# Key bias of a fused attention and feed-forward kernel: written into the M banks by VectorE (key tiles 0 and 1) and ScalarE (2 and 3) ahead of the projection, in place of a bias matmul

## The chip, the cores and the metric

One Trainium2 chip, one of its cores. The metric is the device time of one execution in microseconds (us); lower is better. The kernel before has a median of 607.3 us over three runs (607.04 to 607.37).

## The reference

The input x is 8 x 1024 x 256 in float32. The reference is a linear-attention layer and a feed-forward layer, each with a residual and a plain layer norm behind it:

```
q = elu(x Wq' + bq) + 1;  k = elu(x Wk' + bk) + 1;  v = x Wv' + bv     (16 heads of 16)
attn = (q (k' v)) / (q . sum(k) + 1e-6);  x1 = norm(x + attn Wo' + bo)
h = norm(x1) * g1 + c1;  h = gelu(h T(w1)' + b1);  h = norm(h) * g2 + c2
out = norm(x1 + h T(w2)' + b2)          T: weights rounded to -1, 0, 1 times a scale
```

What matters here is `bk`, the bias of the keys: 256 numbers, one for each key column, the same for every token. In the kernel the bias that is added is `bk + 1`, and the keys are `max(exp(min(k, 0)), k + 1)`.

## The kernel before

**Tiling.** The 8192 tokens are 16 halves of 512 tokens (half of a batch's sequence), and a half is 4 tiles of 128 tokens. The state `k' v` of a sequence needs both its halves, so queries, keys and values of half n + 2 are made while half n is finished. Halves 0 and 1 are written out, halves 2 to 11 run in a loop of 5 laps with two halves each, 12 and 13 are written out, and 14 and 15 have an order of their own (L816 to L874). Halves 0 to 13 are "near": they project for half n + 2.

**Precision.** Activations and the weights of the attention are split in a high and a low part (`xt_hi`, `xt_lo`, `wkv_hi`, `wkv_lo`), so a product is three matmuls of 128 contraction rows for each of the two chunks of E.

**PSUM.** Eight banks: three T banks (attention sums, transposes, output projection), two M banks (keys with values, and the rows of the second feed-forward matmul), two F banks, and `state`. Each kind is handed out in a fixed round: `Uses.take()` gives the number of a use and its bank, and every engine counts the same uses. A writer waits until the use before the last in its bank has been drained (`t_drained`, `m_drained`).

**Keys and values.** `project_kv` (L563) fills an M bank with 128 x 512: six matmuls of 512 columns (keys in columns 0 to 255, values in the rest), then one of 256 columns at L576, which multiplies a matrix of ones by `bk_parts`, whose rows 0 and 1 hold the high and the low part of `bk + 1`. ScalarE's `keys_values` (L896) copies the values to `v_sb`, then makes the exponentials of the keys; VectorE's `make_k` (L1064) takes the maximum into `k_sb` and counts up `m_drained`.

**The order of a half h >= 2**, written out by hand for each engine:

- TensorE, `half` (L741): first query chunk of h + 2 (L558); `project_kv(0)`; `attend` tiles 0 and 1 (L601); `feed_2` of half h - 2, tile 3 (16 matmuls, L658); `attend` tiles 2 and 3; `project_kv(1)`; transposes of `attn` (L534); second query chunk; one transpose of the GELU output of half h - 1; `project_o` (L613); three more such transposes; `project_kv(2)` and `(3)`; `sum_state` (L587); `turn_z` (L545); `feed_2(h-1, 0)`; `sum_state`; then the eight `feed_1` chunks (L637) with `feed_2(h-1, 1)` behind chunk 1 and `feed_2(h-1, 2)` behind chunk 3, and a transpose of the GELU output of h behind each of the chunks 4 to 7 (`turn_gelu(h, 0, 0)` to `(h, 0, 3)`).
- VectorE, `half` (L1351): `make_attn` of tiles 0 and 1 (L1099, L1103, L1106); `make_k(0)`; `make_y2(h-2, 3)` (L1172); `make_attn` of tiles 2 and 3; `make_q(0)` (L1061); the low parts of the turned `attn` (L1051); `make_k(1)`; `gelu_stats` (L1114); `y1_rows` (L1133, L1137), and so on; at the end the loop over eight `make_g_lo` (L1195), with `make_y2(h-1, 0)` to `(h-1, 2)`, `x_lo` (L1217) and four `gelu_stats(0, t)` among them.
- ScalarE, `half` (L957): `exps_q(0)`, `keys_values(0)`, `hi_parts` of the turned `attn` (L883), `keys_values(1)`, `exps_q(1)`, `keys_values(2)` and `(3)`, then `hi_parts` of the turned z and the eight GELUs (L912) with their high parts (L917).

GpSimd makes the powers, the row updates of `x1_e` (L428, L463, L473) and of `x_bo` (L390), and the normalised output; SyncE starts the DMAs.

Of the kernel before, what the change touches and what calls it, by code (L numbers as in the profile page):

```python
# [28 lines left out]
ALU = mybir.AluOpType  # L29
# [39 lines left out]
def block_kernel(nc, x, x_turned, wq, wkv, wo, w1, w2, vectors, bk, bv, bo, b2, out):  # L69
# [53 lines left out]
    with ExitStack() as ctx:  # L123
# [42 lines left out]
        bk_last = sb("bk_last", [2, E])  # L166
# [5 lines left out]
        ce_rows = sb("ce_rows", [2, E])  # L172
# [68 lines left out]
        bk_row = y2[0:2, 1, NT - 1, :]  # L241
        w1_raw = g[:, 0:4, :].rearrange("p a s -> p (a s)")
# [29 lines left out]
        exp_k_made = sem("exp_k_made")  # L272
        state_summed = sem("state_summed")
# [36 lines left out]
        def _(sp):  # L310
# [18 lines left out]
            load_x(Half(1))  # L329
            sp.wait_ge(xt_made, 2)  # L330
# [197 lines left out]
        def _(pe):  # L528
# [48 lines left out]

            def sum_state(h, kv_drained, tiles=range(NT)):

                if h.par == 0 and h.n >= 2 and 0 in tiles:  # L580
                    pe.wait_ge(kv_made, (h.n // 2) * 2 * EC + 2 * EC * h.lap)
                pe.wait_ge(m_drained, kv_drained)
                for t in tiles:
                    for c in range(EC):
                        first = h.par == 0 and t == 0
                        last = h.par == 1 and t == NT - 1
                        mm = pe.matmul(state[:, c * AW:c * AW + P + 1], k_sb[:, t, c * P:c * P + P],  # L587
                                       v_sb[:, t, c, 0:P + 1], start=first and c == 0, stop=last,
                                       skip_group_check=True)
                if h.par == 1 and NT - 1 in tiles:  # L590
                    mm.then_inc(state_summed, 1)
# [140 lines left out]
            def spread_rows(tu):  # L732

                u, bank = tu.take()
                pe.wait_ge(t_drained, u)
                pe.wait_ge(prep, PREP_PICK)
                for i in range(2):
                    mm = pe.matmul(T[bank][:, i * E:i * E + E], pick[:, i], ce_rows[:], start=True, stop=True)
                mm.then_inc(t_filled, 1)

            def half(h):  # L741
                tu, mu, fu = t_uses(h), m_uses(h), f_uses(h)
                near, late = h.n < NH - 2, h.n >= 1
                if near:
                    pe.wait_ge(xt_made, h.at(1, 3))
                    project_q(h.ahead(2), 0, fu)
                    project_kv(0, mu)
# [4 lines left out]
                if h.n >= 2:  # L752
                    feed_2(h.ahead(-2), NT - 1, mu)
# [3 lines left out]
                if near and h.n >= 1:  # L757
                    project_kv(1, mu)
                if near:
                    first_keys_drained = mu.first + mu.k  # L760
# [17 lines left out]
                if near:  # L778
                    for t in range(2, NT):
                        project_kv(t, mu)  # L780
                    kv_drained = mu.first + mu.k
# [96 lines left out]
        def _(act):  # L878
# [27 lines left out]

            def make_gelu(h, j, fu):
                u, bank = fu.take()
                act.wait_ge(f_filled, u + 1)
                if h.n >= 1 and j % 4 == 0:  # L910
                    act.wait_ge(g_lo_made, h.ahead(-1).at(HC, j + 4))
                act.activation(g[:, j], F[bank][:], ACT.Gelu, scale=step[:, 0:1],  # L912
                               bias=b1_all[:, j:j + 1]).then_inc(gelu_made, 1)
# [43 lines left out]
            def half(h):  # L957
# [4 lines left out]
                if near:  # L962
                    exps_q(h.ahead(2), 0, fu)
                    keys_values(h.ahead(2), 0, mu)
                if h.n >= 2:
                    mu.take()
# [3 lines left out]
                if near:  # L970
                    keys_values(h.ahead(2), 1, mu)
                    exps_q(h.ahead(2), 1, fu)
                    keys_values(h.ahead(2), 2, mu)
                    keys_values(h.ahead(2), 3, mu)
# [12 lines left out]
                make_g_hi(h, HC - 1)  # L987
                if h.n < NH - 3:
                    act.activation(table[:, 1:2], ones[:, 0:1], ACT.Exp)
# [54 lines left out]
        def _(dve):  # L1044
# [19 lines left out]
            def make_k(h, t, mu):  # L1064

                _, bank = mu.take()
                dve.wait_ge(exp_k_made, h.at(NT, t + 1))
                dve.tensor_tensor(k_sb[:, t], exp_k[:, t % 2], M[bank][:, 0:E], ALU.max).then_inc(m_drained, 1)

# [167 lines left out]
            done(dve.tensor_scalar(bk_last[:], bk_row, ident[0:2, 1:2], None, ALU.mult))  # L1237
            done(dve.tensor_tensor(row_sign[:], ident[0:2, 0:1], ident[0:2, 1:2], ALU.subtract))
            settled()
            done(dve.scalar_tensor_tensor(bk_parts[0:2, :], f32(bk_parts[0:2, :]), row_sign[:], bk_last[:], ALU.mult,  # L1240
# [96 lines left out]
            def make_ce_rows(tu):  # L1337
                u, bank = tu.take()
                dve.wait_ge(t_filled, u + 1)
                dve.tensor_copy(ce_rows[:], T[bank][0:2, 0:E]).then_inc(t_drained, 1)  # L1340
# [10 lines left out]
            def half(h):  # L1351
# [3 lines left out]
                if near:  # L1355
                    make_k(h.ahead(2), 0, mu)
                if h.n >= 2:
                    make_y2(h.ahead(-2), NT - 1, mu)
                make_attn(h, tu, 2)
                if near:  # L1360
                    make_q(h.ahead(2), 0, fu)
# [32 lines left out]
                if h.n == 0:  # L1394
                    x_lo(h.ahead(3), xt_hi, xt_lo)
                for j in range(HC):
# [8 lines left out]
                    if late and j in FEED_2_AFTER:  # L1405
                        t = 1 + FEED_2_AFTER.index(j)
                        make_y2(h.ahead(-1), t, mu)
                    if j == 2 and 1 <= h.n < NH - 3:
# [174 lines left out]
```

## Time and profile before

| | us |
|---|---|
| median of 3 runs | 607.3 |
| the profiled execution | 607.25 |
| its span, first to last instruction | 605.5 |
| around the span | 1.75 |
| TensorE busy | 591.7 (98%) |
| VectorE busy | 520.8 (86%) |
| GpSimd busy | 401.4 (66%) |
| ScalarE busy | 385.5 (64%) |

How to read it: PE is TensorE's matmul, PEld its weight load, DVE is VectorE, ACT ScalarE, POOL GpSimd. Times are from the start of the span. A matmul's duration includes its way through the array, and consecutive ones overlap, so what a matmul costs the engine is the distance from its start to the next start. VectorE's rows overlap a little too: one starts up to 0.08 us before the row ahead of it ends, where it does not wait for it.

### The profile page before, as it was taken

What the parts mean: (1) busy time and instruction counts of PE and PEld (TensorE: products, weight loads), DVE (VectorE), ACT (ScalarE), POOL (GpSimd) and SP (SyncE); (2) the same over time, 40 slices, a digit from 0 to 9 for tenths busy, and PEclk for the clock granted to TensorE, in tenths of its full rate; (3) what the DMA queues carried; (4) which work ended last, traced back from release to release, by engine and by line L of the source; (5) the groups of instructions that cost most, each with busy time, mean ns of one, the idle gap of its engine ahead of it and who ended that gap; (6) DMA issues with size and microseconds to landing.
All of it is one profiled execution on the core that took longest, in us unless ns stands there. A gap on an engine that the chain in (4) does not pass through costs nothing.

```text
span 605.5 us, 12215 instructions
## 1 busy us (share of the span) xinstructions
PE 591.7 (98%) x3898; PEld 527.6 (87%) x3898; DVE 520.8 (86%) x1340; ACT 385.5 (64%) x660; POOL 401.4 (66%) x569
## 2 busy tenths in 40 slices
PE   9999999999999999999999999999999999999995
PEld 7886898989989898998989999898998989897785
DVE  4887889878988889878998789987898888888997
ACT  6747758574776847577684775757477584714661
POOL 1478249195783948669395775939578394898483
PEclk9999999999999999999999999999999999999999
DMA  8402010002002030100203011030200102000002
GB/s 317 141 23 69 2 36 36 35 2 88 18 11 93 0 104 0 69 35 0 104 0 104 0 56 48 0 104 0 94 10 16 56 1 71 0 36 2 35 1 106
DMA packets 8673, 29.09 MB, mean 48 GB/s; under 512 B 1090, under 2 KB 1732, under 8 KB 8388
## 3 DMA queue, kind: packets, MB, share of 16 engines
q1 hardware_dynamic: 8352, 28.45, 13.3%
q8 instruction: 16, 0.26, 0.2%
q10 hardware_dynamic: 292, 0.28, 0.1%
q14 instruction: 13, 0.11, 0.1%
HBM read 20.33 MB, written 8.39 MB: 47 GB/s over the span
## 4 chain that ended last, share of the span: by engine, by line
PE 83%; DVE 7%; POOL 4%; ACT 3%; issue 2%; DMA 1%; SPq 0%; POOLq 0%; DVEq 0%
PE F L637 17%; PE M L658 17%; PE M L572 12%; PE T L534 11%; PE T L613 7%; PE F L558 6%; PE state L587 4%; PE T L601 4%; PE T L545 2%; POOL g L402 1%; POOL g L399 1%; DVE g_lo L1195 1%; PE M L576 1%; DVE st L1114 1%; DMA attn<-in_wkv 1%
## 5 line engine op out<-in xcount | busy, mean ns | idle before, releaser
L912 ACT ACTIVATE g<-F,b_all,step 128x512 f32<-128x512 f32 x128 | 99.6, 778 | 51.4 <-PE F L637 51.0
L1195 DVE SCALAR_TENSOR_TENSOR g_lo<-g,vec,g_hi 128x512 fp32r<-128x512 f32 x128 | 113.5, 889 | 19.6 <-ACT g_hi L917 18.9
L658 PE MATMUL M<-w_t,g_hi 128*128 128x256 f32 x496 | 124.8, 289 | 1.2 <-DVE g_lo L1195 0.6
L658 PE MATMUL M<-w_t,g_lo 128*128 128x256 f32 x496 | 121.5, 281 | 0.0
L637 PE MATMUL F<-at_hi,w_t 128*128 128x512 f32 x240 | 100.2, 418 | 0.5 <-ACT g L912 0.5
L658 PEld LDWEIGHTS M<-w_t,g_hi 128*128 128x128 f32 x496 | 93.2, 188 | 3.4 <-DVE g_lo L1195 1.0
L637 PE MATMUL F<-at_lo,w_t 128*128 128x512 f32 x240 | 95.0, 396 | 0.0
L658 PEld LDWEIGHTS M<-w_t,g_lo 128*128 128x128 f32 x496 | 93.6, 189 | 1.2
L917 ACT ACTIVATE g_hi<-g,vec 128x512 fp32r<-128x512 f32 x128 | 89.8, 714 | 0.0
L1114 DVE BATCH_NORM_STATS2 st<-T 128x6 f32<-128x512 f32 x128 | 87.0, 686 | 1.1 <-PE T L534 1.1
L453 POOL TENSOR_TENSOR r<-var,minus_half 128x4 f32<-128x4 f32 x16 | 16.8, 1047 | 103.9 <-DVE var L1148 103.9
L390 POOL TENSOR_TENSOR x_bo<-x_bo,bo_all 128x256 f32<-128x256 f32 x64 | 69.8, 1122 | 17.1 <-DMA x_bo<-in_x 17.0
L534 PE MATMUL T<-ident,g 128*128 128x128 f32 x512 | 73.9, 274 | 0.7 <-DVE st L1114 0.5
L534 PEld LDWEIGHTS T<-ident,g 128*128 128x128 f32 x512 | 60.6, 141 | 14.8 <-issue 2.2
L899 ACT ACTIVATE v_sb<-M 128x256 f32<-128x256 f32 x64 | 24.4, 382 | 72.6 <-PE M L576 72.5
L428 POOL TENSOR_TENSOR x_e<-x_e,mean_rows 128x256 f32<-128x256 f32 x60 | 56.7, 956 | 0.0
L637 PEld LDWEIGHTS F<-at_hi,w_t 128*128 128x128 f32 x240 | 45.2, 188 | 8.4 <-ACT g L912 1.6
L411 POOL TENSOR_TENSOR r<-var,minus_half 128x4 f32<-128x4 f32 x16 | 16.6, 1036 | 52.9 <-DVE minus_mean L1124 52.9
L637 PEld LDWEIGHTS F<-at_lo,w_t 128*128 128x128 f32 x240 | 45.4, 189 | 6.9
L473 POOL TENSOR_TENSOR x_e<-x_e,e_all 128x256 f32<-128x256 f32 x64 | 47.0, 767 | 6.0 <-ACT x_e L1030 4.7
L883 ACT ACTIVATE at_hi<-T 128x512 fp32r<-128x512 f32 x30 | 16.3, 596 | 53.1 <-PE T L534 53.1
L463 POOL TENSOR_SCALAR x_e<-y,r,shift 128x256 f32<-128x256 f32 x60 | 44.8, 761 | 0.1
(192 smaller groups left out, 1476.9 us busy)
## 6 DMA issues: line engine op xcount, KB each, us to landing
x_bo<-in_x SPq DMA_DIRECT2D x16, 512.0 KB, 3.3
xt_raw<-in_x_turned SPq DMA_DIRECT2D x15, 512.0 KB, 3.7
out<-y SPq DMA_DIRECT2D x15, 512.0 KB, 2.9
g<-in_w SPq DMA_DIRECT2D x2, 1024.0 KB, 9.2
xt_raw<-in_x_turned SPq DMA_DIRECT2D x2, 256.0 KB, 3.7
attn<-in_wkv SPq DMA_DIRECT2D x1, 512.0 KB, 5.3
y<-in_wq ACTq DMA_DIRECT2D x1, 256.0 KB, 3.7
y<-in_wo SPq DMA_DIRECT2D x1, 256.0 KB, 10.8
```

The lines of the kernel that those rows point to most:

```text
L390: rows = pool.tensor_tensor(x_bo[:, h.par, t], x_bo[:, h.par, t], bo_all[:], ALU.add)
L428: pool.tensor_tensor(x1_e[:, h.par, t - 1], x1_e[:, h.par, t - 1], mean_rows[:, (t - 1) % 2], ALU.add).then_inc(x1_c_made, 1)
L463: pool.tensor_scalar(x1_e[:, h.par, t], y1[:, t], r1[:, 0, t:t + 1], shift1[:, t:t + 1], ALU.mult, ALU.add).then_inc(x1_made, 1)
L473: pool.tensor_tensor(x1_e[:, h.par, t], x1_e[:, h.par, t], e_all[:], ALU.add).then_inc(x1_e_made, 1)
L534: mm = pe.transpose(T[bank][:, at * P:at * P + P], src, ident[:])
L572: pe.matmul(M[bank][:], xt[:, ec, t * P:t * P + P], w[:, ec], start=(k == 0), stop=False)
L637: mm = pe.matmul(F[bank][:], w1_t[:, ec, j * P:j * P + P], part[:, ec], start=(k == 0), stop=(k == 2 * EC - 1))
L658: mm = pe.matmul(rows[:, 0:E], part[:, h.par, j, t * P:t * P + P], w2_t[:, j], start=(j == 0 and part is g_hi), stop=(j == HC - 1 and part ...
L912: act.activation(g[:, j], F[bank][:], ACT.Gelu, scale=step[:, 0:1], bias=b1_all[:, j:j + 1]).then_inc(gelu_made, 1)
L917: act.activation(g_hi[:, h.par, j], g[:, j], ACT.Identity, scale=vcol("g2", j)).then_inc(g_hi_made, 1)
L1114: dve.bn_stats(st2[:, t, part], T[bank][:]).then_inc(t_drained, 1)
L1195: dve.scalar_tensor_tensor(g_lo[:, h.par, j], g[:, j], vcol("g2", j), f32(g_hi[:, h.par, j]), ALU.mult, ALU.subtract).then_inc(g_lo_made, 1)
```

## The change

Only the 12 near halves from half 2 on are touched (`h.n >= 2` and `near`). The bias matmul at L576 is left out there. Instead, a tile `seed` of 128 x 512 holds `bk + 1` in each partition (columns 0 to 255) and zeros (256 to 511), and is written into the M bank before the six matmuls, which all accumulate (`start=False`). VectorE writes it for key tile 0, behind `make_y2(h-1, 2)` of the half before, and for key tile 1, behind `make_y2(h-2, 3)`; ScalarE writes it for tiles 2 and 3, ahead of `keys_values(1)` and of `keys_values(2)`. Each writer waits for the drain of the bank's use before. The order changes with it: TensorE does `feed_2(h-2, 3)` where `project_kv(0)` was, tile 0 of the keys goes between the two pairs of `attend`, and VectorE's `make_k(0)` goes behind the second `make_attn`. `seed` is loaded by one more DMA in the setup and finished by VectorE in half 0; `bk_last` and `ce_rows` move into rows of `y2`.

```diff
+        seed = sb("seed", [P, 2 * E])
+        bk_last = y2[0:2, 1, 1, :]
+        ce_rows = y2[0:2, 1, 0, :]
...
+            sp.dma_start(seed[:, 0:E], bk.rearrange("(a e) -> a e", a=1).to_broadcast([P, E])).then_inc(bk_all_loaded, 16)
...
+            def project_seeded_kv(h, t, mu):
+                _, bank = mu.take()
+                pe.wait_ge(m_seeded[t // 2], h.ahead(-4).at(2, t % 2 + 1))
+                k = 0
+                for xt, w in ((xt_hi, wkv_hi), (xt_lo, wkv_hi), (xt_hi, wkv_lo)):
+                    for ec in range(EC):
+                        mm = pe.matmul(M[bank][:], xt[:, ec, t * P:t * P + P], w[:, ec], start=False,
+                                       stop=(k == 3 * EC - 1), skip_group_check=True)
+                        k += 1
+                mm.then_inc(m_filled, 1)
...
     # TensorE, half(h)
                     project_q(h.ahead(2), 0, fu)
+                if h.n >= 2:
+                    feed_2(h.ahead(-2), NT - 1, mu)
+                else:
                     project_kv(0, mu)
                 attend(h, 0, tu)
                 attend(h, 1, tu)
                 if h.n == 0:
                     project_kv(1, mu)
-                if h.n >= 2:
-                    feed_2(h.ahead(-2), NT - 1, mu)
+                elif near and h.n >= 2:
+                    project_seeded_kv(h.ahead(2), 0, mu)
                 attend(h, 2, tu)
                 attend(h, 3, tu)
-                if near and h.n >= 1:
+                if h.n == 1:
                     project_kv(1, mu)
+                elif near and h.n >= 2:
+                    project_seeded_kv(h.ahead(2), 1, mu)
...
                     for t in range(2, NT):
-                        project_kv(t, mu)
+                        if h.n < 2:
+                            project_kv(t, mu)
+                        else:
+                            project_seeded_kv(h.ahead(2), t, mu)
...
     # ScalarE
+            def seed_keys(h, t):
+                u, bank = m_uses(h).ahead(1 + t)
+                act.wait_ge(m_drained, u - 1)
+                act.activation(M[bank][:], seed[:], ACT.Identity).then_inc(m_seeded[1], 1)
...
                 if near:
+                    if h.n >= 2:
+                        seed_keys(h, 2)
                     keys_values(h.ahead(2), 1, mu)
                     exps_q(h.ahead(2), 1, fu)
+                    if h.n >= 2:
+                        seed_keys(h, 3)
                     keys_values(h.ahead(2), 2, mu)
...
+                if h.n == 1:
+                    act.wait_ge(seed_made, 2)
...
     # VectorE
+            def seed_keys(h, t):
+                u, bank = m_uses(h).ahead(1 + t)
+                dve.wait_ge(m_drained, u - 1)
+                dve.tensor_copy(M[bank][:], seed[:]).then_inc(m_seeded[0], 1)
...
                 make_attn(h, tu, 0)
-                if near:
+                if h.n < 2:
                     make_k(h.ahead(2), 0, mu)
-                if h.n >= 2:
+                else:
                     make_y2(h.ahead(-2), NT - 1, mu)
+                    if near:
+                        seed_keys(h, 1)
                 make_attn(h, tu, 2)
                 if near:
+                    if h.n >= 2:
+                        make_k(h.ahead(2), 0, mu)
                     make_q(h.ahead(2), 0, fu)
...
                 if h.n == 0:
                     x_lo(h.ahead(3), xt_hi, xt_lo)
+                    dve.wait_ge(bk_all_loaded, 16)
+                    dve.tensor_scalar(seed[:, 0:E], seed[:, 0:E], 1.0, None, ALU.add).then_inc(seed_made, 1)
+                    dve.memset(seed[:, E:2 * E], 0.0).then_inc(seed_made, 1)
...
                         make_y2(h.ahead(-1), t, mu)
+                        if t == 2 and h.n < NH - 3:
+                            seed_keys(h.ahead(1), 0)
```

## Rows read from the trace of the kernel before

**Rows 1.** The page: engines' busy time, and the chain that ended last, by engine

```profile
PE 591.7 (98%) x3898; PEld 527.6 (87%) x3898; DVE 520.8 (86%) x1340; ACT 385.5 (64%) x660; POOL 401.4 (66%) x569
PE 83%; DVE 7%; POOL 4%; ACT 3%; issue 2%; DMA 1%; SPq 0%; POOLq 0%; DVEq 0%
```

**Rows 2.** Windows, half 7: length, then busy PE, PEld, DVE, ACT, POOL; clock, DMA

```profile
278.10:314.04 35.94, 35.94 (x244) 32.42 (x242) 33.14 (x85) 24.12 (x42) 24.95 (x36) 1.00 0.12 44
```

**Rows 3.** Timeline of PE, start of half 7: start us, length us, what

```profile
277.75 0.60 PE L534 MATMUL T<-ident,g 128*128 128x128 f32 x4
278.10 0.48 PE L558 MATMUL F<-xt_hi,wq_hi 128*128 128x512 f32 x1
...
279.59 0.62 PE L572 MATMUL M<-wkv_hi,xt_hi 128*128 128x512 f32 x2
...
281.09 1.09 PE L601 MATMUL T<-kv,q_t 128*128 128x136 f32 x8
283.93 1.09 PE L601 MATMUL T<-kv,q_t 128*128 128x136 f32 x8
284.77 0.72 PE L572 MATMUL M<-wkv_hi,xt_hi 128*128 128x512 f32 x2
...
286.25 0.28 PE L576 MATMUL M<-bk_parts,ones_r 128*128 128x256 f32 x1
286.37 1.04 PE L534 MATMUL T<-ident,attn 128*128 128x128 f32 x8
...
289.06 0.39 PE L613 MATMUL T<-wo_hi,at_hi 128*128 128x256 f32 x1
```

**Rows 4.** Timeline of DVE, end of half 6 and start of half 7

```profile
276.26 0.47 DVE L1172 SCALAR_TENSOR_TENSOR y<-M,r_step,x_e 128x256 f32<-128x256 f32 x1
276.65 0.68 DVE L1114 BATCH_NORM_STATS2 st<-T 128x6 f32<-128x512 f32 x1
...
282.29 0.24 DVE L1099 TENSOR_SCALAR den<-T 128x16 f32<-128x16 f32 x2
...
282.77 0.75 DVE L1106 TENSOR_TENSOR attn<-T,inv_den 128x256 f32<-128x256 f32 x2
...
284.16 0.48 DVE L1172 SCALAR_TENSOR_TENSOR y<-M,r_step,x_e 128x256 f32<-128x256 f32 x1
```

**Rows 5.** Timeline of DVE, half 7, from the low parts of attn on

```profile
287.64 1.29 DVE L1051 TENSOR_TENSOR at_lo<-T,at_hi 128x512 fp32r<-128x512 f32 x2 [0.80 <-ACT at_hi L883]
289.21 0.42 DVE L1068 TENSOR_TENSOR k_sb<-exp_k,M 128x256 f32<-128x256 f32 x1 [0.29 <-ACT exp_k L905]
...
290.79 0.69 DVE L1133 TENSOR_TENSOR y<-T,x_bo 128x512 f32<-128x512 f32 x1 [0.55 <-PE T L613]
291.52 0.75 DVE L1137 BATCH_NORM_STATS2 st<-y 128x6 f32<-128x256 f32 x2
```

**Rows 6.** Copies and one-tensor operations of VectorE, by line: ns min/median/max

```profile
L1345 DVE COPY c_all<-T x1: 415/415/415, 58.8 to 58.8; 128x256 f32<-128x256 f32 x1
...
L1260 DVE TENSOR_SCALAR g<-g x1: 1211/1211/1211, 28.9 to 28.9; 128x2048 f32<-128x2048 f32 x1
```

**Rows 7.** Timeline of ACT, half 6: a GELU and a plain scaling of 512 columns

```profile
270.72 0.71 ACT L917 ACTIVATE g_hi<-g,vec 128x512 fp32r<-128x512 f32 x1
271.33 0.77 ACT L912 ACTIVATE g<-F,b_all,step 128x512 f32<-128x512 f32 x1
```

**Rows 8.** Timeline of PE, half 6, around the transposes of z

```profile
261.45 1.04 PE L545 MATMUL T<-ident,z 128*128 128x128 f32 x8
262.24 0.36 PE L658 MATMUL M<-w_t,g_hi 128*128 128x256 f32 x1
```

**Rows 9.** Timeline of DVE, half 6, the third statistics of the GELU output's second part

```profile
260.93 0.69 DVE L1114 BATCH_NORM_STATS2 st<-T 128x6 f32<-128x512 f32 x1
```

**Rows 10.** VectorE beside GpSimd, by line: ns min/median/max over the whole run

```profile
L1195 DVE SCALAR_TENSOR_TENSOR g_lo<-g,vec,g_hi x128: 726/881/1307, 55.9 to 588.1; 128x512 fp32r<-128x512 f32 x128
...
L1172 DVE SCALAR_TENSOR_TENSOR y<-M,r_step,x_e x62: 470/473/485, 89.1 to 597.0; 128x256 f32<-128x256 f32 x62
```

More of the change, by code:

```diff
@@ L165, in block_kernel @@
         bk_parts = sb("bk_parts", [P, E], F32R)
-        bk_last = sb("bk_last", [2, E])
+        seed = sb("seed", [P, 2 * E])
         row_sign = sb("row_sign", [2, 1])
@@ L171, in block_kernel @@
         b1_all = sb("b1_all", [P, HC])
-        ce_rows = sb("ce_rows", [2, E])
         pick = sb("pick", [2, 2, P])
@@ L272, in block_kernel @@
         exp_k_made = sem("exp_k_made")
+        bk_all_loaded = sem("bk_all_loaded")
+        seed_made = sem("seed_made")
+        m_seeded = [sem("m_seeded_dve"), sem("m_seeded_act")]
         state_summed = sem("state_summed")
@@ L737, in spread_rows @@
                 for i in range(2):
-                    mm = pe.matmul(T[bank][:, i * E:i * E + E], pick[:, i], ce_rows[:], start=True, stop=True)
+                    mm = pe.matmul(T[bank][:, i * E:i * E + E], pick[:, i], ce_rows, start=True, stop=True)
                 mm.then_inc(t_filled, 1)
@@ L963, in half @@
                     exps_q(h.ahead(2), 0, fu)
+                    if h.n >= 2:
+                        mu.take()
                     keys_values(h.ahead(2), 0, mu)
-                if h.n >= 2:
-                    mu.take()
                 hi_parts(a_hi_made, at_hi, tu)
@@ L1236, in _ @@
             done(dve.tensor_copy(bk_parts[0:2, :], bk_row))
-            done(dve.tensor_scalar(bk_last[:], bk_row, ident[0:2, 1:2], None, ALU.mult))
+            done(dve.tensor_scalar(bk_last, bk_row, ident[0:2, 1:2], None, ALU.mult))
             done(dve.tensor_tensor(row_sign[:], ident[0:2, 0:1], ident[0:2, 1:2], ALU.subtract))
             settled()
-            done(dve.scalar_tensor_tensor(bk_parts[0:2, :], f32(bk_parts[0:2, :]), row_sign[:], bk_last[:], ALU.mult,
+            done(dve.scalar_tensor_tensor(bk_parts[0:2, :], f32(bk_parts[0:2, :]), row_sign[:], bk_last, ALU.mult,
                                           ALU.add))
@@ L1339, in make_ce_rows @@
                 dve.wait_ge(t_filled, u + 1)
-                dve.tensor_copy(ce_rows[:], T[bank][0:2, 0:E]).then_inc(t_drained, 1)
+                dve.tensor_copy(ce_rows, T[bank][0:2, 0:E]).then_inc(t_drained, 1)
             def make_ce(tu):
@@ L1354, in half @@
                 make_attn(h, tu, 0)
-                if near:
+                if h.n < 2:
                     make_k(h.ahead(2), 0, mu)
-                if h.n >= 2:
+                else:
                     make_y2(h.ahead(-2), NT - 1, mu)
+                    if near:
+                        seed_keys(h, 1)
                 make_attn(h, tu, 2)
                 if near:
+                    if h.n >= 2:
+                        make_k(h.ahead(2), 0, mu)
                     make_q(h.ahead(2), 0, fu)
```

## The prediction

> **What bounds the kernel now.** I read the page first, then the windows of single halves, then the timelines of TensorE and VectorE side by side. TensorE is busy for 98% of the span and holds 83% of the chain that ended last [rows 1]. A half takes 35.94 us and TensorE is busy in all of them, at the full granted clock, 2.4 GHz [rows 2]. So every matmul taken away from a half shortens it, as long as TensorE does not begin to wait. VectorE is busy 33.14 us of the same half: 2.8 us are free over the whole of it, but not where this change needs them. From the start of the statistics at 276.65 to the end of the attention pair at 283.52 (282.77 + 0.75), VectorE's timeline has fourteen instructions and no idle time between them [rows 4]; it runs behind TensorE there, and TensorE does not notice because each bank it wants has just come free. The question is how much of that distance is left.
>
> **What is removed.** The bias matmul shows 0.28 us, but the transposes behind it start 0.12 us after it [rows 3], and that is its price: 4 x 0.12 = 0.48 us a half, at most 12 x 0.48 = 5.8 us in the 12 halves touched. The swaps of TensorE's blocks keep the number of changes between long and short matmuls, so I price the order itself at nothing.
>
> **What a seed costs VectorE.** The trace has no copy from SBUF into PSUM. Lower bound: the one-tensor operation within SBUF, 2048 columns in 1.21 us, two columns a cycle, which for 512 would be about 0.45 us [rows 6]. Upper: the slowest `g_lo` of the same width, 1.31 us [rows 10]. I take the nearest rows, those of VectorE that touch PSUM: a copy of 256 columns out of PSUM takes 0.415 us [rows 6], statistics over 512 columns 0.68 us [rows 4]. The difference, some 0.27 us for 256 columns, is one column a cycle. So a seed lasts 0.68 us and the next operation starts 0.60 us behind it. The seed also waits for VectorE's own y2. An operation that does not wait starts 0.08 us before the one ahead ends (276.26 + 0.47 = 276.73, next start 276.65) [rows 4]; one that waits for it starts 0.04 us after (290.79 + 0.69 = 291.48, next 291.52) [rows 5]. That is 0.12 us more, so 0.72 us a seed.
>
> The Trainium skill (VectorE: DVE Perf Modes, "What auto-detection actually checks") gives float32 its two-element mode only where the single source and the destination are both in SBUF. By that rule the seed goes at one element a cycle; by the SBUF row alone it would be at two, which is the second rival below. No copy into PSUM is in this trace.
>
> **Seed 0 (key tile 0).** It stands behind the y2 that ends at 276.73, so the statistics of 276.65 start at 277.37 and end at 278.05. TensorE's fourth transpose of that stage, `turn_gelu(h, 0, 3)`, started at 277.75 [rows 3] and needs that T bank. From VectorE's end to TensorE's matmul it takes 0.13 us (low parts end at 287.64 + 1.29 = 288.93 [rows 5], matmul at 289.06 [rows 3]), so it starts at 278.18: TensorE waits 0.43 us. This is not added below, since the same late VectorE holds it again, for longer, at the next place.
>
> **Seed 1 (key tile 1).** `make_attn` of tiles 0 and 1 starts at 282.29 + 0.72 = 283.01 and ends at 284.24. The k of tile 0 is gone from here, so y2 follows at 284.16 and ends at 284.64 (in the old half `make_k` stood between, and y2 started at the same 284.16 [rows 4]: removing it pays for the later start). The seed runs from 284.68 to 285.36, and the projection of tile 1 can start at 285.49. TensorE gets there at 285.1: 278.10 + 0.43, + 1.49 queries, + 1.92 (16 x 0.12) `feed_2`, + 0.84 attends, + 1.48 tile 0, + 0.84 attends [rows 3]. So it waits 0.4 us more, and starts 0.72 us later than the 284.77 of before. Without its bias matmul the turn of `attn` comes at 285.49 + 1.48 = 286.97, **0.60 us later** than 286.37. VectorE's second attention pair (from 285.28, 1.23 us as the first) ends at 286.51 and does not hold it.
>
> **ScalarE's seeds.** Seed 2 stands ahead of `keys_values(1)`. ScalarE's own writes into PSUM are not in the trace either. A scaling of 512 columns within SBUF holds it for 0.61 us (270.72 to 271.33), a GELU for 0.68 (0.77 less the same overlap) [rows 7]; I take the scaling, which is the same kind of operation, with 0.5 and 0.68 us as ends (no cost, and +0.13 us, in what follows). `make_k(1)` waits for ScalarE already (0.29 us), so it comes 0.61 us later; VectorE then had 0.55 us free ahead of `y1` [rows 5]. So `y1` is 0.06 us late, and the transposes of TensorE that wait for its bank with it: **+0.06 us**. Seed 3 falls where ScalarE has nothing until the projection of tile 2; I price it at nothing (0.61 us if that cover went).
>
> **Tiles 2 and 3** save 0.24 us, but TensorE then comes earlier to a VectorE that does not. In the transposes of z the second bank starts about 0.4 us behind 261.45 [rows 8], at 261.87, and needs statistics that end at 261.62 [rows 9], plus 0.13 us: 0.12 us of room. With the half 0.24 us shorter, 0.12 us are lost again. I keep **-0.14 us**. Behind that, `feed_1`, GELU, `g_lo` and `y2(h-1, 2)` follow TensorE as before, so the cycle closes and each half repeats it.
>
> **Setup.** One 128 KB load behind the others on SyncE's queue, a 256-column addition and a memset in half 0, where VectorE waits for ScalarE before its first `g_lo`: nothing, at worst 0.6 us once.
>
> **Sum.** +0.60 + 0.06 - 0.14 = +0.52 us a half (12 halves): +6.2 us, rounded down to +6 as the last of these places may hold a little less. 607.25 + 6.0 = 613.2 us; the profiled execution is 0.05 us from the median of 607.3, so this stands for the median too. By the same sum every 0.1 us in the price of a VectorE seed is worth 0.2 us a half, as there are two on the path: 2.4 us in all. The change breaks even at a seed of 0.68 - 0.26 = 0.42 us.
>
> **The rivals.** A measurement of this kernel can tell a change from none from about 0.2%, 1.2 us.
>
> 1. *TensorE keeps its gain: faster.* Place: the two banks at 277.75 and 284.77. It decides if VectorE reaches the seeds with 0.7 us to spare, because it catches up ahead of them (its `g_lo` vary from 0.73 to 1.31 us [rows 10], and a later start may meet a quieter GpSimd). Then 4 x 0.12 x 12 = 5.8 us go: 601.5 us. Against it: no idle time in 6.9 us of VectorE [rows 4]. Chance 0.10.
> 2. *The seed is cheap.* At two columns a cycle it lasts 0.45 us, 0.23 less than taken: 0.52 - 0.46 = +0.06 us a half, 608.0 us, and down to 606 with nothing lost on ScalarE's path and in the transposes of z. For it: the SBUF row [rows 6]. Against: every row with PSUM. Chance 0.12, half of it below 606.1.
> 3. *The seed is dear.* It reads SBUF while GpSimd does, and stretches as `g_lo` does, from 0.73 to a median of 0.88: +0.15 a seed, +0.30 a half, 616.9 us; beyond 618 if by more. Against: y2, with one operand in SBUF and one in PSUM, stays at 0.47 to 0.485 us [rows 10]. Chance 0.10.
> 4. *A wash.* The stalls are half of what I make them, or the order frees something that I do not see (`make_k(0)` no longer waits 0.3 us for its exponential): within 1.2 us of 607.3. Chance 0.06.
>
> **How the numbers follow.** The forecast, 613.2 us with a range of its own from 609 to 615.5, has 0.62. Faster by over 0.2%: 0.10 and 0.06 of rival 2, 0.16. Within: 0.06 and 0.06, 0.12. Slower: 0.62 and 0.10, 0.72. The range of 8 in 10 reaches from 605.0, which takes in rival 2 and leaves out rival 1, to 616.5, which leaves out the dearer half of rival 3.
>
> **What would show it.** In the changed profile: COPY rows on VectorE, 128x512 from `seed` to M, 24 of them, at 0.68 us; 24 on ScalarE; TensorE no longer busy in the whole of a half, with waits of the transposes for `st` (about 0.4 us a half) and of the seeded projection for the seed (about 0.4 us); a half of about 36.45 us. Wrong would be: a seed under 0.5 us, idle time on VectorE ahead of `den`, or TensorE still busy in all of a half of 35.5 us.

## The result and the profile after

The changed kernel has a median of **615.08 us** (three runs, 614.74 to 615.16) against 607.30 for the kernel before: a ratio of 1.0127, with a 95% interval of 1.0114 to 1.0141. It is slower, by 7.8 us, and the forecast of 613.2 is 1.9 us below it. The profiled execution took 615.16 us.

The page after, first lines of the engines and the head of the chain (they answer to [rows 1]):

```profile
span 613.1 us, 12185 instructions
...
PE 593.9 (97%) x3850; PEld 522.1 (85%) x3850; DVE 535.6 (87%) x1366; ACT 399.0 (65%) x684; POOL 399.5 (65%) x569
...
PE 67%; DVE 15%; issue 7%; ACT 4%; POOL 4%; DMA 1%; DVEq 0%; SPq 0%; POOLq 0%; ACTq 0%
```

TensorE held 83% of the chain before and holds 67% now; VectorE has 15% of it. The seeds are there as described, in the list of the tile `seed` (ns least, median, most; first and last start):

```profile
L1111 DVE COPY M<-seed x24: 694/695/696, 97.2 to 507.5; 128x512 f32<-128x512 f32 x24
...
L936 ACT ACTIVATE M<-seed x24: 582/596/610, 109.8 to 514.2; 128x512 f32<-128x512 f32 x24
```

Two halves in windows from the first query matmul of one to that of the next, PE busy alone (as [rows 2], where 35.94 of 35.94 us were busy):

```profile
282.25:318.88 36.63, 36.23 (x239) 1.00 0.12 43
318.88:355.31 36.43, 36.08 (x238) 1.00 0.13 43
```

A half takes 36.4 to 36.6 us, and TensorE stands still in it. Where, the waits over the whole span say (us in total, times, longest). They are idle times between two rows, and a row of PE reaches beyond the time that it holds the engine, so the waits below are worked out from starts. Before, the transposes waited for `st` once, 0.5 us, and there was no seed to wait for:

```profile
PEld T L539 <- DVE st L1157: 7.7, 10, 0.8
...
PE T L539 <- DVE st L1157: 4.9, 13, 0.6
...
PEld M L590 <- DVE M L1111: 3.5, 12, 0.9
```

Now half 7 on TensorE's timeline, which answers to [rows 3] (start, us, then the line and the tiles):

```profile
281.13 0.39 PE L654 MATMUL F<-at_lo,w_t 128*128 128x512 f32 x1
281.84 0.66 PE L539 MATMUL T<-ident,g 128*128 128x128 f32 x4 [0.32 <-DVE st L1157]
282.25 0.48 PE L563 MATMUL F<-xt_hi,wq_hi 128*128 128x512 f32 x1
...
285.66 1.09 PE L618 MATMUL T<-kv,q_t 128*128 128x136 f32 x8
286.50 0.72 PE L590 MATMUL M<-wkv_hi,xt_hi 128*128 128x512 f32 x2
...
287.98 1.09 PE L618 MATMUL T<-kv,q_t 128*128 128x136 f32 x8
289.09 0.74 PE L590 MATMUL M<-wkv_hi,xt_hi 128*128 128x512 f32 x2
...
290.60 1.04 PE L539 MATMUL T<-ident,attn 128*128 128x128 f32 x8
```

There are two places. The transposes would have started 0.23 us behind 281.13, at 281.36, and start at 281.84: 0.48 us of wait, and the next matmul comes 0.41 us behind them instead of the 0.35 of [rows 3] (278.10 - 277.75), so this place costs 0.54 us. And the projection of key tile 1: the attends cost 0.84 us (285.66 to 286.50) where nothing is waited for, and 1.11 us (287.98 to 289.09) ahead of seed 1: 0.27 us, and 0.03 us more behind the restart (290.60 - 289.09 = 1.51 instead of 287.98 - 286.50 = 1.48). The projection of tile 0 waits for nothing.

The same stretch on VectorE, which answers to [rows 4]:

```profile
279.99 0.47 DVE L1215 SCALAR_TENSOR_TENSOR y<-M,r_step,x_e 128x256 f32<-128x256 f32 x1
280.49 0.69 DVE L1111 COPY M<-seed 128x512 f32<-128x512 f32 x1
281.10 0.69 DVE L1157 BATCH_NORM_STATS2 st<-T 128x6 f32<-128x512 f32 x1
281.70 0.73 DVE L1238 SCALAR_TENSOR_TENSOR g_lo<-g,vec,g_hi 128x512 fp32r<-128x512 f32 x1
...
286.47 0.16 DVE L1142 TENSOR_SCALAR den<-T 128x16 f32<-128x16 f32 x1
286.79 0.17 DVE L1142 TENSOR_SCALAR den<-T 128x16 f32<-128x16 f32 x1 [0.16 <-PE T L618]
...
287.83 0.48 DVE L1215 SCALAR_TENSOR_TENSOR y<-M,r_step,x_e 128x256 f32<-128x256 f32 x1
288.34 0.69 DVE L1111 COPY M<-seed 128x512 f32<-128x512 f32 x1
```

The seed stands 0.50 us behind the start of its own `y2`, the statistics 0.61 us behind the seed. But look at `den`: VectorE waits there 0.16 us **for TensorE**. From there on VectorE is no longer late in this half. The prediction had named idle time on VectorE ahead of `den` as a sign that it would be wrong.

### The profile page after: what moved, and what is told of

It reads as the page before. It is cut to its first block, busy times and chain, and to the rows that moved or that the text cites. A ratio compares the mean times of both kernels' runs of the same rounds, so it can differ in the third digit from the quotient of the medians.

```text
span 613.1 us, 12185 instructions
## 1 busy us (share of the span) xinstructions
PE 593.9 (97%) x3850; PEld 522.1 (85%) x3850; DVE 535.6 (87%) x1366; ACT 399.0 (65%) x684; POOL 399.5 (65%) x569
## 4 chain that ended last, share of the span: by engine, by line
PE 67%; DVE 15%; issue 7%; ACT 4%; POOL 4%; DMA 1%; DVEq 0%; SPq 0%; POOLq 0%; ACTq 0%
PE M L675 15%; PE M L590 10%; PE F L654 10%; PE T L539 8%; PE T L630 7%; PE F L563 6%; PE state L604 4%; PE T L618 3%; DVE g_lo L1238 3%; DVE st L1157 3%; PE T L550 2%; DVE y L1215 2%; ACT g_hi L948 2%; DVE xt_lo L1260 2%; POOL g L407 1%
## 5 line engine op out<-in xcount | busy, mean ns | idle before, releaser
L478 POOL TENSOR_TENSOR x_e<-x_e,e_all 128x256 f32<-128x256 f32 x64 | 50.4, 818 | 6.0 <-ACT x_e L1067 4.7
L468 POOL TENSOR_SCALAR x_e<-y,r,shift 128x256 f32<-128x256 f32 x60 | 45.5, 770 | 0.1
```

The source lines that it names most:

```text
L468: pool.tensor_scalar(x1_e[:, h.par, t], y1[:, t], r1[:, 0, t:t + 1], shift1[:, t:t + 1], ALU.mult, ALU.add).then_inc(x1_made, 1)
L478: pool.tensor_tensor(x1_e[:, h.par, t], x1_e[:, h.par, t], e_all[:], ALU.add).then_inc(x1_e_made, 1)
```

## The experiments

All edits are to the changed kernel unless said otherwise. "In the loop" is the distance from one `project_o` to the next in halves 3 to 11, read from TensorE's timeline; it was 35.92 to 35.94 us before and is 36.35 to 36.71 after. The kernel before was run beside each group and had 607.05, 607.14 or 607.17 us; ratios are to it.

**1. The order alone.** TensorE's and VectorE's new order is kept, no seed is written, every tile has its bias matmul.

```diff
                 elif near and h.n >= 2:
-                    project_seeded_kv(h.ahead(2), 0, mu)
+                    project_kv(0, mu)
...
-                    if near:
-                        seed_keys(h, 1)
...
-                        if t == 2 and h.n < NH - 3:
-                            seed_keys(h.ahead(1), 0)
```

> The new order of all engines, but no seeds: all four tiles keep their bias matmul. Theory A (the loss is the time of VectorE's two seeds on a path that has no slack; the order is free): within 1 us of before, 607.3 us, a half at 35.9 us. Rival B (the order itself loses, since only 4.8 us of TensorE work now cover the attention pairs and y2 instead of 6.8): 610 us or more, with waits of TensorE for attn.

Measured: 607.34 us, ratio 1.0004 (0.9994 to 1.0013), 35.93 to 35.97 us in the loop. The order costs nothing that can be told, as priced.

**2 to 4. Who writes seed 0 and seed 1.** In run 2 ScalarE writes seed 0, behind its last `make_g_hi`; in run 3 it writes seed 1, ahead of `keys_values(0)`; in run 4 both. VectorE keeps the other. (Here and in runs 7 to 9 each tile's seed has a semaphore of its own.)

```diff
                 make_g_hi(h, HC - 1)
...
+                if 1 <= h.n < NH - 3:
+                    seed_keys(h.ahead(1), 0)
```

```diff
                     if h.n >= 2:
                         mu.take()
+                        seed_keys(h, 1)
                     keys_values(h.ahead(2), 0, mu)
```

> Seed 0 moves to ScalarE, behind its last g_hi of the half before, where it has 1.9 us to spare further on; seed 1 stays on VectorE. Theory A: the T bank of turn_gelu(h,0,0) comes free in time again and only the wait for seed 1 is left, about 0.3 us; the turn of attn is 0.06 us late, 0.15 us come back behind it: 606.2 us (605 to 608). Rival C (each VectorE seed costs its own half of the loss wherever it stands): 611.2 us. Rival B: above 610.

> Seed 1 moves to ScalarE, ahead of keys_values(0); seed 0 stays on VectorE. Theory A: the wait of the fourth GELU transpose (about 0.5 us) stays, and the seed still comes behind a late y2, since ScalarE waits for it: 612.3 us (611 to 614). Rival C: 611.2 us. If seed 0 were harmless, near 606.

> Both seeds move to ScalarE, at the places of the two runs above, so VectorE writes no seed. Theory A: VectorE is back where it was; TensorE waits up to 0.2 us for seed 1, which stands behind y2: 605.0 us (603 to 606.5), faster than before. Rival B: above 610. If ScalarE's seeds delay its own exponentials and the high parts of attn: 607 or more.

| VectorE writes | us | ratio (95%) | in the loop |
|---|---|---|---|
| seeds 0 and 1 (the change) | 615.08 | 1.0127 (1.0114 to 1.0141) | 36.35 to 36.71 |
| seed 0 (run 3) | 613.99 | 1.0114 (1.0097 to 1.0131) | 36.26 to 36.62 |
| seed 1 (run 2) | 607.06 | 0.9999 (0.9989 to 1.0009) | 35.83 to 35.92 |
| none (run 4) | 605.99 | 0.9983 (0.9973 to 0.9992) | 35.74 to 35.83 |

All three lie in their expected ranges. Nearly all of the loss is seed 0: taking it off VectorE gives back 8.0 us (615.08 to 607.06, and 613.99 to 605.99 where seed 1 is off too), taking seed 1 off gives 1.1 us either way. The wait ahead of tile 1 keeps its size with seed 0 gone (run 2: attends at 284.62, projection at 285.73, 1.11 us as in the changed kernel).

**5. Seed 0 one instruction later.** VectorE writes it behind `gelu_stats(0, 0)` instead of ahead of it. VectorE does the same work; only the T bank is free earlier. The theory of the prediction, that one lateness of VectorE is seen at the T bank and again at seed 1, had to leave most of the loss in place.

```diff
                         gelu_stats(0, j - 4, tu)
+                        if j == 4 and late and h.n < NH - 3:
+                            seed_keys(h.ahead(1), 0)
...
-                        if t == 2 and h.n < NH - 3:
-                            seed_keys(h.ahead(1), 0)
```

> The changed kernel, with VectorE's seed 0 one instruction later, behind the statistics that free the T bank of the first GELU transpose. Theory D (both waits of TensorE are one lateness of VectorE, seen twice: freeing the T bank only moves the wait to seed 1): TensorE no longer waits for the statistics, but some 0.8 us for seed 1; 612.5 us (611 to 614). Rival E (the loss is the T bank: without seed 0 in front of those statistics the kernel is back where it was, as in the run that moved it to ScalarE): 607 us.

Measured: 608.10 us, ratio 1.0017 (1.0008 to 1.0027), 35.82 to 35.96 us in the loop. In the loop the theory fell. What is left of the loss is half 2, which is 1.41 us longer than before (more on it below). Half 7 on VectorE:

```profile
277.18 0.47 DVE L1215 SCALAR_TENSOR_TENSOR y<-M,r_step,x_e 128x256 f32<-128x256 f32 x1
277.58 0.68 DVE L1157 BATCH_NORM_STATS2 st<-T 128x6 f32<-128x512 f32 x1
278.18 0.67 DVE L1111 COPY M<-seed 128x512 f32<-128x512 f32 x1
278.77 0.74 DVE L1238 SCALAR_TENSOR_TENSOR g_lo<-g,vec,g_hi 128x512 fp32r<-128x512 f32 x1
...
280.04 0.73 DVE L1238 SCALAR_TENSOR_TENSOR g_lo<-g,vec,g_hi 128x512 fp32r<-128x512 f32 x1
...
281.30 0.73 DVE L1238 SCALAR_TENSOR_TENSOR g_lo<-g,vec,g_hi 128x512 fp32r<-128x512 f32 x1
...
282.56 0.82 DVE L1238 SCALAR_TENSOR_TENSOR g_lo<-g,vec,g_hi 128x512 fp32r<-128x512 f32 x1
283.29 0.33 DVE L1142 TENSOR_SCALAR den<-T 128x16 f32<-128x16 f32 x2
```

The transposes start at 278.56 with no wait. `den` is 283.29 - 278.56 = 4.73 us behind them; before it was 282.29 - 277.75 = 4.54 us [rows 3, 4]. The copy takes 0.6 us, yet VectorE is 0.19 us later; against run 2, where it writes no seed 0, it is 0.10 us later (283.18 - 278.55 = 4.63 us there). The rest comes back in the four `g_lo`: 0.74 + 0.73 + 0.73 + 0.82 = 3.02 us, where run 2 has 0.92 + 0.73 + 0.88 + 0.98 = 3.51 us in the same places. They now run beside another part of GpSimd's work:

```profile
274.99 3.56 POOL L395 TENSOR_TENSOR x_bo<-x_bo,bo_all 128x256 f32<-128x256 f32 x3
278.51 1.01 POOL L440 TENSOR_TENSOR r<-var,minus_half 128x4 f32<-128x4 f32 x1
...
280.07 3.73 POOL L468 TENSOR_SCALAR x_e<-y,r,shift 128x256 f32<-128x256 f32 x4
```

The first `g_lo` starts at 278.77, behind the long `x_bo` additions, instead of in their last part. Why the third and the fourth are short beside L468, which itself takes 3.73 us here, is not shown.

**6. A shorter seed.** VectorE seeds the 256 key columns only. It leaves out the zeros under the values, so those columns start from what the bank held.

```diff
-                dve.tensor_copy(M[bank][:], seed[:]).then_inc(m_seeded[0], 1)
+                dve.tensor_copy(M[bank][:, 0:E], seed[:, 0:E]).then_inc(m_seeded[0], 1)
```

> The changed kernel, but VectorE writes only columns 0 to 255 of its two seeds, so the value half of key tiles 0 and 1 is summed onto what the bank held, where it is accumulated (left out: the zeros under the values). A copy of 256 columns should last 0.43 us instead of 0.695. Theory A (every 0.1 us of a VectorE seed is worth 0.2 us a half as long as TensorE waits): both waits shrink to about 0.2 and 0, and the time falls to 607 us (606 to 608.5). If the loss came from the wait on its own y2 or from the order: above 611.

Measured: 608.97 us, ratio 1.0034 (1.0019 to 1.0048), above the 607 forecast and its range. The copy lasts 0.427 to 0.429 us in all 24. The wait at the T bank shrinks to 0.21 us in half 7, the one ahead of tile 1 is gone, and a small one shows that the longer ones had covered, of the turn of `attn` for VectorE's second pair, 0.05 us and as much for the restart in that half (its rows count idle weight loads):

```profile
PEld T L539 <- DVE st L1157: 5.0, 10, 0.5
PEld T L539 <- DVE attn L1149: 4.5, 13, 0.7
```

**7. Tiles 2 and 3 alone.** Only ScalarE seeds; tiles 0 and 1 keep the bias matmul in the new order.

```diff
                 elif near and h.n >= 2:
-                    project_seeded_kv(h.ahead(2), 0, mu)
+                    project_kv(0, mu)
...
-                    project_seeded_kv(h.ahead(2), 1, mu)
+                    project_kv(1, mu)
```

> ScalarE's part alone: tiles 2 and 3 are seeded by ScalarE, tiles 0 and 1 keep their bias matmul, in the new order. Theory A: 0.15 us a half are won (0.24 us of matmuls less what the transposes of z wait for): 605.5 us (604.7 to 606.3). If ScalarE's seed 2 makes y1 late, as 0.06 us a half was priced: 606.2.

Measured: 606.18 us, ratio 0.9983 (0.9974 to 0.9993), 35.81 to 35.86 us in the loop: 0.1 us a half of the 0.24 that two bias matmuls are worth, near the 0.14 kept in the prediction.

**8 and 9. No seed for tile 1.** Its bias matmul comes back, at 0.12 us, and VectorE no longer writes seed 1. In run 8 ScalarE writes seed 0, in run 9 VectorE does, at the later place of run 5.

```diff
                 elif near and h.n >= 2:
-                    project_seeded_kv(h.ahead(2), 1, mu)
+                    project_kv(1, mu)
...
-                    if near:
-                        seed_keys(h, 1)
```

> ScalarE seeds tiles 0, 2 and 3, tile 1 keeps its bias matmul, VectorE writes none. Nothing waits for a seed any more: 0.12 us more a half than with tiles 2 and 3 alone, 604.1 us (603 to 605.2), the fastest of the versions tried. If it is not below the version in which ScalarE seeds all four (605.99 us), the wait for seed 1 there cost nothing.

> VectorE writes seed 0 behind the statistics of the first GELU transpose, tile 1 keeps its bias matmul, ScalarE seeds tiles 2 and 3. Theory F (formed after the run with the later seed 0: a VectorE seed is free where no bank hangs on the instruction behind it, since the later g_lo fall into GpSimd's short operations and are shorter; what is left of that run's loss is the wait for seed 1): TensorE waits for nothing new, 604.6 us (604 to 605.6), the same as with ScalarE's seed 0. If VectorE's 0.6 us still cost something at the attention pair: 606 or more.

Run 8: **604.56 us**, ratio 0.9959 (0.9945 to 0.9973), 35.68 to 35.81 us in the loop: the fastest kernel of the study, 2.6 us under the one before. Run 9: 606.09 us, ratio 0.9982 (0.9972 to 0.9991), a miss of 1.5 us to the forecast of 604.6, and what its expectation gave for a cost at the attention pair (606 or more), though its loop is as fast (35.68 to 35.82 us). The difference is mostly half 2, whose `project_o` comes 36.86 us behind that of half 1, against 35.99 in run 8. There the late copy does hold TensorE, in the attends:

```profile
104.78 0.62 PE L618 MATMUL T<-kv,q_t 128*128 128x136 f32 x4
105.85 0.61 PE L618 MATMUL T<-kv,q_t 128*128 128x136 f32 x3 [0.44 <-DVE attn L1149]
```

**10. Seed 0 twice.** At the place of the change VectorE copies seed 0 again, behind a wait for its first copy: one more step of the same kind in front of the T bank's statistics.

```diff
                 dve.wait_ge(m_drained, u - 1)
+                if t == 0:
+                    dve.tensor_copy(M[bank][:], seed[:]).then_inc(once, 1)
+                    dve.wait_ge(once, h.ahead(-2).at(1, 1))
                 dve.tensor_copy(M[bank][:], seed[:]).then_inc(m_seeded[0], 1)
```

> The changed kernel with seed 0 written twice, one after the other, in its old place ahead of the statistics: 0.72 us more for VectorE a half (0.60 and 0.12 for the wait on itself). Theory F: it goes straight to TensorE by the T bank of turn_gelu(h,0,0), one for one, 12 x 0.72 = 8.6 us: 623.7 us (622 to 625). If VectorE made it good again in shorter g_lo before anything waited: below 620.

Measured: 625.44 us, ratio 1.0302 (1.0285 to 1.0319), 10.4 us over the change where 8.6 were expected, and above the range. The place of the transposes in half 7:

```profile
285.33 0.39 PE L655 MATMUL F<-at_lo,w_t 128*128 128x512 f32 x1
286.77 0.66 PE L540 MATMUL T<-ident,g 128*128 128x128 f32 x4 [1.05 <-DVE st L1161]
287.18 0.48 PE L564 MATMUL F<-xt_hi,wq_hi 128*128 128x512 f32 x1
```

286.77 - (285.33 + 0.23) = 1.21, and 0.06 for the restart: 1.27 us, 0.73 more than in the change, and the two copies start 0.73 us apart (284.70 and 285.43). In this half, what is put in front of that bank is paid by TensorE one for one. The other 1.6 us, beside 12 x 0.73 = 8.8, lie in single halves (3, 5, 11, 12 and 13 grow by 0.85 to 0.99 us, the rest by 0.67 to 0.74); beside them the weight loads of the transposes of the GELU output wait 3.3 us more for ScalarE in all (4.2 us, 0.9 in the change). Whether this is the cause was not tried.

**11 and 12. The loop written out.** In the changed kernel the place at the T bank costs more where the loop jumps back (below). Both kernels, the changed one and the one before, were run with halves 2 to 11 written out for all engines.

```diff
-            with pe.Fori(0, LAPS) as lap:
-                half(Half(2, lap))
-                half(Half(3, lap))
+            for n in range(2, 12):
+                half(Half(n))
```

> The changed kernel with its ten halves in the loop written out, no loop. Theory L (at the end of each of four laps TensorE comes out of the wait for the statistics and straight into the loop's branch, which costs 0.19 us, hidden before): 614.3 us (613.9 to 614.7), and no odd half longer than an even one by more than 0.08 us. If the odd halves stay 0.3 us longer, it is their extra work on VectorE (make_kv).

> The kernel before without its loop, the control for the run above: TensorE never runs dry at a lap's end there, so 607.1 us, within 0.3.

Measured: 616.55 us for the changed kernel (ratio 1.0153, 1.0136 to 1.0170) and 608.10 for the one before (1.0015, 1.0006 to 1.0025): both are slower written out, by 1.5 and 0.9 us, and both forecasts (614.3 and 607.1) missed. Counted from `project_o` to `project_o` it is the even halves whose stretch holds the loop's jump; the expectation counts from the first query matmul and calls them odd. The difference between odd and even goes from 0.3 to 0.08 us, as expected, but not because the long ones get shorter: the odd-numbered ones, 36.35 to 36.39 us in the loop, rise to 36.57 to 36.62 us, and the even ones stay at 36.67. The T bank again:

```profile
282.15 0.40 PE L652 MATMUL F<-at_lo,w_t 128*128 128x512 f32 x1
283.11 0.63 PE L537 MATMUL T<-ident,g 128*128 128x128 f32 x4 [0.56 <-DVE st L1153]
283.49 0.48 PE L561 MATMUL F<-xt_hi,wq_hi 128*128 128x512 f32 x1
```

The wait is 283.11 - 282.38 = 0.73 us, not 0.48. Of the 0.25 us more, VectorE has 0.15: its `y2` starts 0.99 us ahead of that `feed_1` matmul (281.16, 282.15) instead of 1.14 (279.99, 281.13). The other 0.10 is TensorE's own: its transposes start 0.15 us behind the end of the statistics (282.27 + 0.69 = 282.96) instead of 0.05 (281.10 + 0.69 = 281.79, 281.84). So the run changes more than the jump, and can't say what the jump alone costs. Why both are later in straight code, and what the written-out kernels pay in general, stays open; the page shows 31 and 23 packets on the two instruction queues instead of 16 and 13, which fits a cost of loading code but doesn't show it.

## Why the prediction came near, and which of its steps failed

**What bounds the kernel, the price of the matmul, the cost of the order.** These held. Run 1 gives the order at nothing. Neither of the grounds of rival 4 is there: the waits are not half of what was reckoned, and the order frees nothing.

**The cost of a seed on VectorE.** Taken at 0.68 us long, 0.60 to the next start and 0.12 for the wait on `y2`, 0.72 in all. Measured: 0.695 us long in all 24. In half 7 the statistics start at 281.10; without the seed they would have started 0.39 us behind the start of `y2`, as in [rows 4], at 280.38: 0.72 us. With run 6 the rate is (0.695 - 0.428) / 256 columns = 1.04 ns a column, the same as of [rows 6] and [rows 4] taken together. The cheap seed of rival 2 is thereby excluded, and so is the dear one of rival 3: it does not stretch beside GpSimd. By the Trainium skill (VectorE: DVE Perf Modes, "What auto-detection actually checks"), float32 at two elements needs source and destination in SBUF; the trace agrees, with 0.695 us for 512 columns.

**Seed 0 at the T bank.** Predicted 0.43 us, measured 0.54 (0.48 of wait and 0.06 of restart). Two of its terms were off and partly cancel: the matmul comes 0.05 us behind the statistics, not 0.13, and the statistics start 0.03 us ahead of the last `feed_1` matmul (281.10, 281.13), where 277.37 against 277.52 had been reckoned, 0.15. The restart was not in the sum.

**"This is not added below, since the same late VectorE holds it again": the step that failed.** By it VectorE stays late by the whole copy up to seed 1, and the wait at the T bank is only the first sight of a lateness that seed 1 would enforce anyway. The runs show another thing:

- With the T bank free in time (run 5) the loss is gone in the loop, although VectorE still makes both copies. So in the loop the wait at the T bank is a cost of its own, one for one with what stands in front of the statistics (run 10), and it is nearly the whole loss (run 3 against run 2).
- VectorE does catch up, 0.49 us in four `g_lo` in run 5, which was the mechanism of rival 1 and had a chance of 0.10 for the whole of it. In the changed kernel the same four take 0.73 + 0.74 + 0.82 + 0.98 = 3.27 us, 0.24 less than in run 2. It comes too late for the T bank, whose statistics stand ahead of all four. By `den` VectorE waits for TensorE (0.16 us), which the wait at the T bank has made late.
- In half 2, where VectorE does not catch up, the prediction's reading is the right one. Run 5 takes the wait at the T bank away there too, and gains nothing: from the last `feed_1` matmul to the turn of `attn` it is 107.88 - 97.58 = 10.30 us with the later copy and 108.16 - 97.86 = 10.30 without (rows at the end of this section).
- The wait ahead of tile 1, predicted as 0.4 us more of the same lateness, is 0.30 us, and it is there with seed 0 on ScalarE too. It is seed 1's own: it can't start before `y2` has read the bank (287.83 + 0.48 = 288.31) and ends at 288.34 + 0.69 = 289.03, while TensorE has been there since 287.98 + 0.84 = 288.82. Written by ScalarE (run 4) it still costs 0.17 us (attends at 283.04, projection at 284.05).

That the sum agreed is luck: both readings happen to give about 0.8 us to the two places: 0.43 + 0.4 predicted, 0.54 + 0.30 measured, and 0.24 for two bias matmuls come off. From the last `feed_1` matmul to the turn of `attn` it was 277.52 to 286.37 (8.85 us) before and is 281.13 to 290.60 (9.47 us): +0.62, predicted +0.60. But the advice that follows from the two readings differs: by the prediction's only a cheaper seed helps, by the measured one the same copy one instruction further down costs 7 us less (615.08 to 608.10).

**ScalarE's seeds.** Their length was taken at 0.61 us and is 0.582 to 0.610. Predicted +0.06 us a half at `y1`, measured nothing: `y1` starts 4.41 us behind the turn (295.01 - 290.60), before 4.42 (290.79 - 286.37, [rows 5, 3]). `k` of tile 1 is later by the seed, as said, and takes up the idle time ahead of `y1`.

**Tiles 2 and 3.** Predicted -0.14 us. From `project_o` to the last `feed_1` matmul it was 24.40 us and is 24.24: -0.16. The place of the loss is the predicted one: the transposes of z last 1.14 us instead of the 1.04 of [rows 8], and the next block starts 0.90 us behind them (264.96, 265.86) instead of 0.79 (261.45, 262.24).

**The sum.** 0.62 + 0 - 0.16 = 0.46 us in half 7, predicted 0.52. What each half adds between its `project_o` and the one ahead, for halves 2 to 13: 1.43, 0.43, 0.78, 0.43, 0.70, 0.45, 0.74, 0.42, 0.72, 0.47, 0.46, 0.65, together 7.7 us. Six lie at 0.42 to 0.47, where the forecast had 0.52; what it falls short by lies in two kinds of halves that it took to be like the rest, and 0.1 us in half 13, which is written out and waits at the T bank as run 11 does (500.99 - 500.27 = 0.72 us, 0.15 of it behind the end of the statistics):

- **Half 2** adds 1.43 us. TensorE waits 98.68 - 98.09 = 0.59 us at the T bank and 106.67 - (104.79 + 0.84) = 1.04 us for seed 1 there, where half 7 has 0.48 and 0.27. VectorE was nearer to it already before, with `den` 4.98 us behind the first query matmul (103.42 - 98.44) against 4.19 in half 7 (282.29 - 278.10, [rows 4, 3]), and it regains nothing: its four `g_lo` there take 0.73 + 0.98 + 1.27 + 1.29 = 4.27 us, before 0.92 + 0.98 + 0.98 + 1.30 = 4.18, the last ones beside GpSimd's `x_e` additions. The prediction worked out one half and took it twelve times.
- **The halves behind a jump back of the loop** (4, 6, 8, 10) add 0.70 to 0.78 us. Before, nothing was lost at the jump: the next matmul came 0.35 or 0.36 us behind the transposes in every half. Now, ahead of half 8, it comes 0.59 us behind them (318.88 - 318.29), not 0.41, and the wait is 318.29 - 317.75 = 0.54 us, not 0.48. That is 0.24 of the 0.3 us. The wait is not the whole reason: in run 8, where TensorE does not wait at the T bank, the same distance is 0.38 to 0.46 us ahead of halves 4, 6, 8 and 10. Run 11 shows that the place can cost as much without a jump, so the jump is where the time is seen, not proven to be its cause.

Half 2, and the jump ahead of half 8, on TensorE's timeline:

```profile
97.86 0.39 PE L654 MATMUL F<-at_lo,w_t 128*128 128x512 f32 x1
98.68 0.63 PE L539 MATMUL T<-ident,g 128*128 128x128 f32 x4 [0.43 <-DVE st L1157]
...
104.79 1.16 PE L618 MATMUL T<-kv,q_t 128*128 128x136 f32 x8
106.67 0.72 PE L590 MATMUL M<-wkv_hi,xt_hi 128*128 128x512 f32 x2 [0.72 <-DVE M L1111]
...
108.16 1.03 PE L539 MATMUL T<-ident,attn 128*128 128x128 f32 x8
...
317.52 0.39 PE L654 MATMUL F<-at_lo,w_t 128*128 128x512 f32 x1
318.29 0.66 PE L539 MATMUL T<-ident,g 128*128 128x128 f32 x4 [0.38 <-DVE st L1157]
318.88 0.49 PE L563 MATMUL F<-xt_hi,wq_hi 128*128 128x512 f32 x1
```

Half 2 in run 5: no wait at the T bank, but one in the attends and one for seed 1:

```profile
97.58 0.39 PE L654 MATMUL F<-at_lo,w_t 128*128 128x512 f32 x1
97.82 0.60 PE L539 MATMUL T<-ident,g 128*128 128x128 f32 x4
...
104.92 0.73 PE L618 MATMUL T<-kv,q_t 128*128 128x136 f32 x4 [0.41 <-DVE attn L1149]
106.37 0.73 PE L590 MATMUL M<-wkv_hi,xt_hi 128*128 128x512 f32 x2 [0.72 <-DVE M L1111]
...
107.88 1.03 PE L539 MATMUL T<-ident,attn 128*128 128x128 f32 x8
```

**Setup** was priced at nothing, and `project_o` of half 0 comes at 40.18 us instead of 40.16. The other profiled executions have it between 39.64 and 40.86 us, so half a microsecond could hide there.

**The rule of 0.2 us a half for 0.1 us of seed** came out near for run 6: 0.27 us shorter, 12 x 0.54 = 6.5 us, measured 6.1. That is the sum of unlike halves: those in the loop get 0.39 to 0.53 us shorter, half 2 0.98. Its reasons are those above, one part at each place, and the second ends where seed 1's 0.30 us are used up.

## What to carry to other kernels

Work put on an engine that runs just ahead of the bottleneck is priced by what stands behind it in that engine's queue: ask which buffer release it delays, and put it behind that release. A wait seen at two places is not one lateness until a run that removes the first shows the second grow; the engine may catch up in between, as in the loop here and not in half 2, or the second may have a cause of its own. Work out the first half and the last beside a steady one before multiplying.

## What the runs showed of the hardware

- VectorE's `g_lo`, with two operands in SBUF, takes from 0.73 to 1.3 us for the same 512 columns, and its length goes with what GpSimd does beside it: 0.729 to 0.754 us in the 12 that have no GpSimd row beside them (kernels before and after together), a median of 1.12 us in the 27 beside the `x_bo` additions. The copy of the seed from SBUF to PSUM hardly varies (0.694 to 0.696 us, and 0.669 to 0.674 us in run 9, where it follows the statistics instead of `y2`). So inserting an operation can shorten those behind it. The Trainium skill (GPSIMD Engine Reference, "Key points") names VectorE's instructions with two SBUF inputs among those in contention with GpSimd; the rows of this case agree.
- ScalarE writes the same 128 x 512 from SBUF into PSUM in 0.58 to 0.61 us, VectorE in 0.695.
- A wait costs TensorE more than its length: the matmul behind the late transposes came 0.38 to 0.41 us after their start instead of 0.35, and 0.57 to 0.66 us after at the loop's jump.
- TensorE's transposes start 0.05 us behind the end of the statistics that they wait for in the loop (half 7), and 0.15 us behind in code that is written out (run 11, and half 13 of the changed kernel).
- Written out, the same ten halves run 0.9 us (before) and 1.5 us (after) slower than as a loop.
